# Another order of products, scores and tiles in the attention iterations

## The diff under test

Only the string is another. It holds each letter as often as before; scores keep their order among themselves, and so do tiles, products, rows and copies. Of its four lines the first:

```diff
-ORDER = ("sssttssttsssttssssttswtssssttsstwsttstswssrtststtwaststtswssttstwstststwsttssttststswtsssttwssst"
+ORDER = ("sttsssttsstsststswstststsstsssttswsststtwtstswastststwststtswtsssttwssstrtttstswtssttswtstssststt"
...
```

More of the change, by code:

```diff
@@ L58 @@
 AHEAD = 80
-ORDER = ("sssttssttsssttssssttswtssssttsstwsttstswssrtststtwaststtswssttstwstststwsttssttststswtsssttwssst"
-         "tttssswtststswssttstswtaststtswsttstswtsttsswttsstswsttsttsswsststtwtstsstwtssttsrststtstswtttss"
-         "swssttstsststststsswsststwstststwststtssratsttsstwtsttsswtsststwssstttwsswsttstswtsttsswstststwt"
-         "ssttswtsstsrtstststwtststswtssswtssttststtssstwttssstwssstttwwta")
+ORDER = ("sttsssttstsststswstststsstsssttswsststtwtstswastststwtststswtsssttwstssrtttstswtssttswtstssststt"
+         "ssststsswstststwtsstwasttsstwstststwtssttswtssttswstttsswtssttststswststtswtstsstrtsstttsswtstts"
+         "swsttststssstsssttsttswsststtwtstswtasststwsttstswststtstsstwstsswttsstswtssttswtsssrtttststswts"
+         "ttsswstttsswsststtwttsstswtsststrsttssttswstssttwstsswsststtswwa")
 class Chain:
```

## The program it belongs to

```python
x = L0_attn_x                       # [4, 2048, 256]
xn = _layernorm(x, axis=-1)
x = x + attention(xn, Wq, Wk, Wv, Wo) + ffn(xn, w_gate, w_up, w_down)

# attention, 16 heads of 16 elements
scores = jnp.einsum('bhqd,bhkd->bhqk', rope(q), rope(k)) / sqrt(16)
scores = jnp.where(causal, scores, finfo.min)
out = jnp.einsum('bhqk,bhkd->bhqd', softmax(scores), v)
out = out.transpose(0, 2, 1, 3).reshape(B, S, D) @ Wo.T
```

## Where the time went without the edit

| | us |
|---|---|
| median of 3 runs | 2512.72 |
| lowest and highest | 2509.68, 2514.95 |
| the profiled execution | 2505.56 |
| its span, from the first to the last instruction | 2503.7 |

### One profiled run, no edit

How to read it: one execution, slowest core, us unless ns; L and a number is a source line. 1 busy time by engine, 2 the same in 40 slices (tenths; PEclk the granted TensorE clock), 3 DMA queues, 4 the chain that set the end, 5 groups by cost and what they waited for, 6 DMA issues and landing times. The chain is left out here.

```text
span 2503.7 us, 54791 instructions
## 1 busy us (share of the span) xinstructions
PE 2397.0 (96%) x16898; PEld 1312.1 (52%) x16898; DVE 2175.5 (87%) x3563; ACT 1553.2 (62%) x3228; POOL 173.4 (7%) x466
## 2 busy tenths in 40 slices
PE   5999999999997899999999999999999999999988
PEld 3565565565564554455454455445455445444446
DVE  8999999999997888989998999988989988889725
ACT  3444444444442177878877878877878877778730
POOL 2101101100101000000000000000000000000100
PEclk8999999999999588999999999989999989999889
DMA  6222222222222402112122112112122122110034
GB/s 204 76 87 72 75 85 75 75 83 77 72 83 75 129 30 71 41 60 74 43 64 70 43 59 75 43 57 76 36 64 72 41 64 66 36 62 11 21 126 175
DMA packets 110443, 178.07 MB, mean 71 GB/s; under 512 B 12768, under 2 KB 35600, under 8 KB 110224
## 3 DMA queue, kind: packets, MB, share of 16 engines
q1 hardware_dynamic: 106880, 168.67, 20.7%
q10 hardware_dynamic: 3344, 6.47, 0.7%
HBM read 97.24 MB, written 76.28 MB: 69 GB/s over the span
## 5 line engine op out<-in xcount | busy, mean ns | idle before, releaser
L1325 DVE TENSOR_REDUCE top<-tile 128x1 f32<-128x512 f32 (+3 forms) x2304 | 1355.5, 654 | 151.4 <-PE tile L1155 105.8
L1251 ACT ACTIVATE prob<-score 128x512 f32<-128x512 f32 (+3 forms) x2560 | 1180.6, 541 | 321.1 <-PE score L1184 157.6
L1184 PE MATMUL score<-qs,ks 51*128 51x512 f32 (+3 forms) x2560 | 846.1, 444 | 5.0 <-ACT prob L1251 5.0
L1155 PE MATMUL tile<-ks,qs 48*128 48x512 f32 (+3 forms) x2560 | 789.5, 441 | 21.0 <-DMA ks<-qkp 20.5
L1203 PE MATMUL acc<-prob,vs 128*32 128x512 f32 (+3 forms) x5120 | 626.0, 565 | 0.0
L1184 PEld LDWEIGHTS score<-qs,ks 51*128 51x128 f32 x2560 | 425.9, 194 | 281.6 <-ACT prob L1251 251.8
L1155 PEld LDWEIGHTS tile<-ks,qs 48*128 48x128 f32 x2560 | 407.2, 196 | 285.3 <-DVE top L1325 242.9
L349 PE MATMUL gu<-wguT,xT 128*128 128x512 f32 (+1 forms) x768 | 312.0, 559 | 0.0
L349 PEld LDWEIGHTS gu<-wguT,xT 128*128 128x128 f32 x768 | 144.1, 191 | 145.7 <-issue 123.7
L1137 PE MATMUL score<-cutb 64*128 64x64 bf16 x2048 | 209.6, 200 | 0.0
L1203 PEld LDWEIGHTS acc<-prob,vs 128*32 128x32 f32 x5120 | 104.2, 110 | 157.2 <-issue 94.5
(11 more groups left out here) (129 smaller groups left out, 1697.3 us busy)
## 6 DMA issues: line engine op xcount, KB each, us to landing
qkp<-parts SPq DMA_DIRECT2D x128, 256.0 KB
vscr<-vt SPq DMA_DIRECT2D x16, 1024.0 KB, 4.4
qs<-qkp SPq DMA_DIRECT2D x128, 128.0 KB, 2.8
ks<-qkp SPq DMA_DIRECT2D x128, 128.0 KB, 2.8
vs<-vscr SPq DMA_DIRECT2D x16, 1024.0 KB, 6.6
oscr<-acc_sb SPq DMA_DIRECT2D x64, 256.0 KB, 2.0
x_all<-in_x SPq DMA_DIRECT2D x16, 512.0 KB, 8.9
qs<-qkp SPq DMA_DIRECT2D x128, 64.0 KB, 2.6
```

Of the source, the lines that this page charges most:

```text
L1155: mm = nc.tensor.matmul(bank[:, h * width:(h + 1) * width], stacked(qs[par], h0 + h * SIDES, ROWS, q0, P), stacked(ks[par], h0 + h * SIDES ...
L1184: mm = nc.tensor.matmul(bank[:, 0:width], stacked(ks[par], h, ROWS_M, kb * P, P), stacked(qs[par], h, ROWS_M, qb * GROUP + off, width), st ...
L1251: nc.scalar.activation(prob[:, k % PROB_SLOTS, 0:width], score[:, k % SCORE_SLOTS, 0:width], ACT.Exp, scale=HEAD ** -0.5).then_inc(probs_r ...
L1325: nc.vector.tensor_reduce(top[:, j, h0:h0 + SIDES * (heads - 1) + 1:SIDES, c:c + 1], bank[:, 0:heads * width].rearrange("p (h c) -> p h c" ...
```

## A guess before measuring

VectorE, busy 85.5 of 92.5 us, was taken to bound an iteration where tiles come often enough, TensorE elsewhere. Gains of 19 us (dry places) and 10 us (clock), 29 in sum, gave a median of 2484 us, range 2448 to 2525.

## Measured

New time over old: 0.985, so faster.

The changed kernel takes **2470.4 us** as the median of four runs (2463.1 to 2485.0), the kernel before 2511.2 us beside it (2508.8 to 2515.0). The ratio is 0.985, with an interval of 0.982 to 0.989: faster by 1.5%, 14 us more than was forecast.

What follows compares the result with a forecast made beforehand.

Steps and rivals of the forecast that it cites:

- VectorE's dry places: Places behind products 27 and 34 where VectorE runs out of tiles: filling them gains 1.2 us an iteration, 19 us in 16.
- The clock: Over the fourteen middle iterations: about 8 falls to the lower clock instead of 10, 4.7 us each, 10 us less.
- The start of an iteration: From product 39 to product 0: 4.0 to 4.4 us without a product instead of 5.4; no gain at full clock by itself.
- Long groups: Mid-iteration groups behind products 8 and 20 get longer: 3.2 us and 3.7 to 4.1 us without a product.
- pricing every event alike gives no gain at all: Side sum for an iteration at full clock: there are as many events as before, so no time is won.
- Row of block 2: Row of maxima moved from behind product 2 to behind product 6: 6.4 us of transfers hidden in 6.8 us.
- The straight line: Share of falls by stretch without a product: 0.71 at 5.4 us, none at 3.1, so 0.34 for 4.2.
- A: Rival: falls almost vanish in the middle iterations, 47 + 19 = 66 us less, 2447 us; chance 0.13.
- C: Rival: dry places only move, 0.5 us lost an iteration against 10 us from the clock, 2511 us; chance 0.10.
- D: Rival: falls stay at the starts and five more come behind product 20, 23.5 us, giving 2536 us; chance 0.18.
- The rule that was weighed: The Trainium skill's rule that idle gaps between bursts make the clock fall; by it this change would move no fall.
- step 5: The clock term: about 8 falls instead of 10 in fourteen iterations, 10 us less.

Runs made afterwards that it cites:

- start undone: The changed kernel with product 0 moved back behind the thirteenth score: 2510.0 us, ratio 1.003.
- last filled: The changed kernel with filler matmuls in the last iteration, for every second tile missing there: 2475.1 us, ratio 0.988.
- half the maxima: The changed kernel with each VectorE reduction reading only half the columns: 2474.9 us in a single execution.
- The two runs on the pace: The changed kernel with VectorE's reductions reading half the columns (2474.9 us), and with 24 tile matmuls an iteration done twice (2559.7 us); one execution each.
- the last kernel: The changed kernel with product 0 behind the seventh score, product 1 behind the thirteenth, and fillers in the last iteration: 2520.3 us, ratio 1.000.
- the kernel with the start alone: The kernel before with only product 0 moved, from behind the thirteenth score to behind the ninth: 2469.7 us, ratio 0.985.

## Review

### Why the prediction came out as it did

It said 2484 (2448 to 2525); the time was 2470.4. Its sum of 29 us stands beside 30 us in the profiled execution, and that is luck: of 19 us for VectorE's dry places and 10 for the clock, the first came to nothing, the second to 40, and two that it did not have, 15.5 lost in the last iteration and 5.8 won behind it, make up the rest.

1. *The start of an iteration*: 4.0 to 4.4 us without a product, and 4.1 was measured (4.6 over the end of the loop). One such start of the kernel after, products 38 and 39, then product 0:

```profile
1336.84 0.86 PE L1203 MATMUL acc<-prob,vs 128*32 128x256 f32 x16
...
1341.81 1.06 PE L1203 MATMUL acc<-prob,vs 128*32 128x512 f32 x8
```

   Product 39 ends at 1337.70, 4.11 us ahead of product 0.

2. *Long groups*: behind products 0, 8 and 20 it put 3.7, 4.2 and 4.9 us; 3.80, 4.52 and 4.98 came. In the middle iterations of the kernel after no fall came behind them. But in three kernels with the same order there ("start undone", "last filled", "half the maxima") four falls of 10.2 us in the middle iterations began late in the group behind product 8, for which the prediction had 3.2 us without a product, as at the harmless places of before (3.5 came). Behind product 20, with 3.9 us, none did.

3. *VectorE's dry places*: **this step failed.** It gave 1.2 us an iteration, 19 us; the iteration at full clock is 0.1 to 0.2 us longer, so 0. The gap behind product 27 did go, and smaller ones came with the thin groups, as foreseen. VectorE of the kernel after, idle in brackets, at three of them, the first and last behind the groups of three scores and one tile:

```profile
1313.13 4.36 DVE L1325 TENSOR_REDUCE top<-tile 128x1 f32<-128x512 f32 x7 [0.75 <-PE tile L1155]
...
1325.02 5.34 DVE L1325 TENSOR_REDUCE top<-tile 128x1 f32<-128x512 f32 x9 [0.51 <-PE tile L1155]
...
1336.44 1.89 DVE L1325 TENSOR_REDUCE top<-tile 128x1 f32<-128x512 f32 x3 [0.97 <-PE tile L1155]
```

   VectorE stands idle 6.5 us in such an iteration (92.60 less 86.09), where it was 7.0 (92.50 less 85.49) and 5.8 was forecast. So some idle time went, and no time with it. The error lies one step earlier, in taking VectorE as the nearer floor because it was busy 85.5 of 92.5 us. TensorE had matmuls in flight for 92.2 us of them, and I set that aside since the page calls their ends modelled. The two runs on the pace say that it was the right one to read. The prediction's own side sum, "pricing every event alike gives no gain at all", was the correct one: as many matmuls, as much time. Adding up the medians of the groups at full clock, from one product to the next, gives 92.6 us before and after. The prediction had 90.4: it priced the ten long groups at 38.7 us and the others at 51.7, and they take about 39.7 and 52.9.

4. *Row of block 2*: hidden, as forecast. SP issues its transfers at the place of the row, and no score waits for them: the first score of the block begins at 1270.53, 3.5 us after the last issue ends.

```profile
1263.97 3.09 SPq L1056 DMA_DIRECT2D qs<-row  x4
```

5. *The clock*: the mechanism was right as far as a shorter stretch at the start goes with fewer falls, **the term was mis-sized: 8 falls and 10 us were forecast; one fall and 40 us were measured in the middle iterations**. The straight line from 0.71 at 5.4 us to none at 3.1 gave 0.34 for 4.2. Five more kernels with a start of 4.1 us (4.6 over the end of the loop) had 6, 3, 3, 3 and 6 falls beside the one of after: 22 in 84 starts, 0.26, and nine in 14 at 4.7. The 42 odd starts had 8 of them, the 42 longer even ones 14. So the line was not far off on average, and the one fall in the profile of after is probably luck. Behind product 20 the line gave 2.8 falls more in fourteen iterations; none came there in the five kernels with the new order, three came behind product 8. The falls that don't come behind product 20 are much of what the term lacked. The fall of after, with 99.1 us against 92.8, cost 6.3 us, and not 4.7.

6. *Not seen*: the last iteration. "5. The clock" counted fourteen iterations and took nothing for the sixteenth, where tiles are missing and TensorE's work is thin as it is. It cost 15.5 us in the profile, and 1.5 us in two others with the same order (96.5 and 96.6 against 95.0), so the 15.5 is not a fixed price of the order.

Of the rivals, **A** was nearest for the middle (falls almost vanish: 47 us it gave, 40 came), and **C** was nearest on full clock (0.5 us lost an iteration it gave, 0.1 to 0.2 came). **D** came true in one place only: the fall behind product 20 did come, but in the last iteration, once, and with 68 us instead of 4.7.

The rule that was weighed ties the fall to idle gaps between bursts and would have put step 5 at 0. The chip says otherwise: TensorE had matmuls in flight for 1300.4 of 1306.2 us after and 1342.9 of 1345.9 before, and the shorter stretch removed falls. In the last iteration the clock stayed at 0.50 for 54.3 us with matmuls in flight for 53.5 of them. By that rule of the Trainium skill ("TensorE: Matmul & The Clock Gate", section "HAM oscillation — how this bites in real kernels"), which speaks of idle gaps, nothing there should have held the clock down. Busy time alone is thus not what counts here. Short idle stretches, with which the prediction said the trace agreed better, don't show in TensorE's row ahead of the fall either, 5.00 of 5.00 us; its ends are modelled, so they can't be excluded. Idle time and falls did go together in one kernel, the one with tiles computed twice: six starts of six with 2.0 to 2.5 us idle, none of eight without.

What stays open: which measure of thinness decides. The stretch without a product orders 5.4, 4.7 and 4.1 us, and fails for the last kernel, which fell behind 3.9 and 3.1 us and not behind 3.4. Nor is it clear why one program on one core has more falls in one execution than in the next; the kernel with the start alone ran between 2457 and 2496 us.

### What to carry to other kernels

Before a dry place of the second engine is priced, give it half its work: if the time stays, that engine doesn't set the pace, and filling its idle places wins nothing. Where the granted clock falls at one place again and again, try to break up the longest run of narrow, slot-bound matmuls there by moving a product on all 128 rows into it; one letter was worth 1.5% here, but moved further still, together with the next product, it was worth nothing. Count falls in several profiles before an order is judged by them. Then look at the iterations that lack part of the work, since their clock can fall and stay low, and don't spread work so evenly that a group has more members than the slots of its ring.

### What the runs showed of the hardware that I had not expected

- A low clock can last: at 1.2 GHz a step of the last iteration is product 1.93 us, three scores 1.22 us, and a wait; in one profile this went on for 68 us, until 11 us past the iteration's end, and in two others with the same order for 20.5 us. With fillers, which need TensorE time themselves, there was no fall in it, and the iteration took 19.5 us less than in that one profile.
- The clock falls with TensorE in flight the whole time (5.00 of 5.00 us ahead of a fall).
- Fillers on 128 rows between matmuls on 48 and 51 rows came 0.76 us apart, and eight of them lengthened an iteration by 3.6 us; a further matmul on 48 rows in its usual place cost 0.12 us.
- A group with four scores instead of three, for a ring of three slots, takes 2.59 us instead of 1.90 at full clock, with the fourth score's weights waiting 0.65 us for ScalarE, and 4.07 instead of 3.01 at half.
- TensorE stood idle for 2.0 us at each turn of the loop in the kernel with 24 more matmuls in an iteration, for 0.4 us in after, and not at all in before. What it waits for there, the profile doesn't show.
